# The second batch's preparation, the gates' rows, the bias sums and three router stages, placed at other units of an attention loop

**Trace summary.** How to read it: one execution, slowest core, us unless ns; L and a number is a source line. 1 busy time by engine, 2 the same in 40 slices (tenths; PEclk the granted TensorE clock), 3 DMA queues, 4 the chain that set the end, 5 groups by cost and what they waited for, 6 DMA issues and landing times.

```text
span 250.6 us, 7410 instructions
## 1 busy us (share of the span) xinstructions
PE 207.4 (83%) x2832; PEld 133.3 (53%) x2832; DVE 164.5 (66%) x581; ACT 171.0 (68%) x234; POOL 110.8 (44%) x193
## 2 busy tenths in 40 slices
PE   7769686989999849938697899999989729999960
PEld 3447253444454314413364367757757518999960
DVE  3999677227788663997644885565472466899860
ACT  5546895768998649944697698899999723344420
POOL 7604274550425202401456953373334210777783
PEclk9997999799999979997999999999999975999995
DMA  5933411336880221002245232234141034353332
GB/s 146 211 98 94 130 35 43 98 102 120 208 269 27 96 95 62 3 21 86 90 122 167 77 107 65 65 101 128 56 115 38 3 97 120 84 61 31 35 35 20
DMA packets 29491, 22.32 MB, mean 89 GB/s; under 512 B 3988, under 2 KB 27811, under 8 KB 29448
## 3 DMA queue, kind: packets, MB, share of 16 engines
q1 hardware_dynamic: 25624, 19.09, 27.1%
q0 software_dynamic: 3136, 2.41, 6.3%
q10 hardware_dynamic: 688, 0.26, 0.4%
HBM read 8.13 MB, written 5.34 MB: 54 GB/s over the span
## 4 chain that ended last, share of the span: by engine, by line
PE 58%; DVE 26%; issue 6%; ACT 4%; DMA 2%; POOL 1%; POOLq 1%; SPq 1%; DVEq 0%; ACTq 0%
PE psV L1537 19%; PE psS L1502 10%; PE psS L1621 6%; ACT pbuf L735 4%; PE psM L1703 3%; PE psS L1703 3%; PE psS L1342 2%; PE psM L1567 2%; PE psM L1572 2%; PE psM L1562 2%; PE psM L1362 2%; PE psM L1547 2%; DVE var L813 2%; DVE qkf L981 2%; DMA xt<-in_L_attn_x 2%
## 5 line engine op out<-in xcount | busy, mean ns | idle before, releaser
L735 ACT ACTIVATE pbuf<-psS 128x1024 f32<-128x1024 f32 x144 | 137.2, 1039 | 33.2 <-PE psS L1502 25.0
L600 POOL TENSOR_SCALAR_AFFINE_SELECT pbuf<-pbuf 128x256 f32<-128x256 f32 x128 | 53.3, 439 | 87.6 <-ACT pbuf L735 86.1
L1537 PE MATMUL psV<-pbuf,vz 128*18 128x128 f32 (+1 forms) x1760 | 80.3, 315 | 9.6 <-DVE ots L1073 3.8
L1537 PEld LDWEIGHTS psV<-pbuf,vz 128*18 128x18 f32 x1760 | 45.7, 99 | 37.4 <-issue 23.6
L1502 PE MATMUL psS<-stack 64*128 64x256 bf16 (+3 forms) x480 | 46.5, 302 | 2.6 <-ACT pbuf L735 1.7
L1502 PEld LDWEIGHTS psS<-stack 64*128 64x128 bf16 x480 | 16.6, 95 | 24.6 <-ACT pbuf L735 11.6
L631 POOL DMA_INDIRECT out<-sq,back x16 | 24.9, 1558 | 6.6 <-issue 4.1
L755 ACT ACTIVATE qkn<-psS,b1c 128x128 f32<-128x128 f32 x32 | 10.0, 364 | 16.9 <-PE psS L1621 16.8
L1621 PE MATMUL psS<-xeT,stack 128*128 128x128 f32 x128 | 19.0, 296 | 0.1
L586 POOL DMA_INDIRECT dispatched<-h,slot x14 | 13.9, 993 | 9.2 <-DVE slot L1196 6.0
L1621 PEld LDWEIGHTS psS<-xeT,stack 128*128 128x128 f32 x128 | 17.3, 210 | 0.5 <-DVE xeT L1226 0.5
(11 more groups left out here) (211 smaller groups left out, 283.3 us busy)
## 6 DMA issues: line engine op xcount, KB each, us to landing
stack<-parts SPq DMA_DIRECT2D x90, 64.0 KB, 2.1
stack<-in_L_ffn_w SPq DMA_DIRECT2D x32, 128.0 KB
stack<-spare SPq DMA_DIRECT2D x8, 256.0 KB, 5.4
dispatched<-zeros SPq DMA_DIRECT2D x8, 132.0 KB, 2.2
dispatched_last<-zeros SPq DMA_DIRECT2D x8, 132.0 KB, 2.2
xe<-dispatched SPq DMA_DIRECT2D x4, 264.0 KB, 4.0
out<-xt SPq DMA_DIRECT2D x3, 256.0 KB, 2.5
stack<-dispatched_last SPq DMA_DIRECT2D x2, 264.0 KB, 2.9
```

Of the source, the lines that this page charges most:

```text
L600: ins = nc.gpsimd.affine_select(out=v, in_=v, compare_op=ALU.is_ge, fill=0.0, base=0, pattern=[[0, 2], [1, P]], channel_multiplier=-1)
L735: nc.scalar.activation(pbuf[n % NPB][:, :, :], psS[n % NPS][:, :, :], ACT.Exp).then_inc(s_exp, 1)
L1537: ins = T_.matmul(psV[r0:r0 + 2 * VW, c[0] * P:(c[0] + len(c)) * P], vz[:, b * NT + j, p // 4, p % 2 * 2 + g, z:z + 2 * VW], src[:, at[0]: ...
```

**Starting point.**

| what | before |
| --- | --- |
| median of 3 runs | 252.03 us |
| the profiled execution's own time | 252.39 us |
| span of its profile | 250.6 us |
| busy: PE, ACT, DVE, POOL | 207.4, 171.0, 164.5, 110.8 us |
| the 144 exponentials (ACT): busy, mean of one | 137.2 us, 1039 ns |
| ACT idle before these exponentials | 33.2 us, 25.0 of it released by PE's scores |
| chain that ended last: PE, DVE, issue, ACT | 58%, 26%, 6%, 4% |
| values matmuls (PE psV), 1760 | 80.3 us |
| scores matmuls (PE psS), 480 | 46.5 us |

**Reference program.**

```python
mod = (_silu(c) @ wmod).reshape(B, 6, 1, -1)          # sa, ca, ga, sb, cb, gb
ga, gb = sign(ga) * max(|ga|, 0.25), sign(gb) * max(|gb|, 0.25)
h = layernorm(x) * (1 + ca) + sa
k, q = layernorm(h @ Wk per head), layernorm(h @ Wq per head);  v = h @ Wv
attn = softmax(where(causal, q k^T / sqrt(8), -inf)) @ v
x = x + ga * (attn @ Wo + bo)
h = layernorm(x) * (1 + cb) + sb
# router: logits = h @ router_w, top-1 gate, place in the expert's queue by a running count, capacity 256
# experts: relu(rows @ w1 + b1) @ w2 + b2, scaled by the gate and by gb, added to x at the token's row
```

**Change tried.** The two tables that hang side steps on units get other unit numbers, and so other orders of steps; so do the units at which GpSimd squares batch 1's queries and keys and sends rows of the router to DRAM. No operation is added, removed or altered.

```diff
-    AT = [(60, 0, "turn"), (62, 0, "project"), (64, 0, "rstd"), (66, 0, "centre"), (67, 0, "modulate"),
-          (68, 0, "turn_h"), (70, 0, "logits"), (76, 0, "counts"),
-          (78, 1, "turn"), (80, 1, "project"), (82, 1, "rstd"), (86, 1, "centre"), (88, 1, "modulate"),
-          (90, 1, "turn_h"), (92, 1, "logits"), (96, 2, "turn"), (98, 2, "project"), (100, 1, "counts"),
-          (102, 2, "rstd"), (106, 2, "centre"), (108, 2, "modulate"), (110, 2, "turn_h"), (112, 2, "logits"),
+    AT = [(70, 0, "turn"), (72, 0, "project"), (73, 0, "rstd"), (76, 0, "centre"), (77, 0, "modulate"),
+          (78, 1, "turn"), (80, 0, "turn_h"), (82, 1, "project"), (86, 0, "logits"), (87, 1, "rstd"),
+          (89, 1, "centre"), (91, 1, "modulate"), (92, 0, "counts"), (96, 1, "turn_h"), (98, 2, "turn"),
+          (100, 1, "logits"), (102, 2, "project"), (104, 2, "rstd"), (107, 2, "centre"), (108, 1, "counts"),
+          (111, 2, "modulate"), (112, 2, "turn_h"), (114, 2, "logits"),
           (118, 3, "turn"), (120, 3, "project"), (122, 2, "counts"), (124, 3, "rstd"), (126, 3, "centre"),
           (127, 3, "modulate"), (128, 3, "turn_h"), (130, 3, "logits"), (138, 3, "counts")]
...
-    SIDE = {0: ("parts", 0), 2: ("parts", 1), 3: ("xn", 2), 4: ("b1", 0), 6: ("xT", 2), 10: ("qk", 0), 14: ("qk", 1),
-            16: ("v", 2), 17: ("var", 0), 18: ("xn", 3), 21: ("var", 1), 24: ("xT", 3), 25: ("newton", 2), 27: ("scale", 0),
-            28: ("qk", 2), 29: ("scale", 1), 32: ("parts", 2), 34: ("qk", 3), 36: ("parts", 3), 37: ("var", 2),
-            38: ("v", 3), 40: ("mod", 0), 41: ("var", 3), 42: ("mod", 1), 43: ("newton", 3), 47: ("scale", 2), 51: ("scale", 3),
-            52: ("parts", 4), 56: ("parts", 5), 54: ("rows", 0), 58: ("bias", 0), 59: ("bias", 1)}
-    SQUARES_AT = {14: 0, 18: 1, 32: 2, 38: 3}
+    SIDE = {0: ("parts", 0), 2: ("parts", 1), 9: ("xn", 2), 10: ("b1", 0), 14: ("xT", 2), 16: ("qk", 0), 18: ("qk", 1),
+            20: ("v", 2), 24: ("var", 0), 25: ("var", 1), 27: ("newton", 2), 28: ("mod", 0), 30: ("scale", 0),
+            31: ("scale", 1), 32: ("parts", 2), 35: ("xn", 3), 36: ("parts", 3), 38: ("mod", 1), 39: ("rows", 0),
+            42: ("xT", 3), 45: ("bias", 0), 46: ("qk", 2), 50: ("qk", 3), 52: ("v", 3), 53: ("var", 2), 55: ("var", 3),
+            57: ("newton", 3), 60: ("scale", 2), 61: ("scale", 3), 62: ("parts", 4), 66: ("parts", 5),
+            99: ("bias", 1)}
+    SQUARES_AT = {18: 0, 21: 1, 49: 2, 53: 3}
...
-    SCATTERS = {n: 1 for n in (80, 81, 82, 83, 108, 109, 110, 111, 130, 131, 132, 133)}
+    SCATTERS = {n: 1 for n in (97, 98, 99, 100, 112, 113, 114, 115, 126, 127, 128, 129)}
```

**Estimate beforehand.** ScalarE's exponentials were taken as the floor, with earlier stretches above it because TensorE and ScalarE wait for VectorE's long side steps. The terms sum to -8 us of 252: 244.5 us, 8 times in 10 between 240 and 250.

**Effect.** New time over old: 1.0347, so slower.

The changed kernel takes 262.16 us (median of 10 runs, 258.77 to 265.61) against 254.12 us for the kernel before, run beside it. The ratio of their times, runs in the slower state left out, is 1.0347, with a 95% interval of 1.0283 to 1.0411.

The account below looks back on a forecast made before the run.

Parts of the forecast that it names:

- units 92 to 143: Last stretch, 50.4 us before: stage 1's logits, two counts and a bias sum land there, TensorE already busy for 48.5; +2 us.
- Units 72 to 91: Router stages 0 and 1 interleave there; VectorE gets about 7 us on top of 15.2 in 22.6; +2 us.
- strongest way to the other side: Units 72 to 120: stricter order of interleaved stages stalls TensorE at each step, swallowing the gain; about 254 us; slower: 0.09.
- Units 46 to 71: These units lose the rows, one bias sum and most of router stage 0, dropping from 35.2 towards 29 us; -6.
- units 20 to 45: TensorE sheds two projections and the Newton steps leave the end of round 2, though the gates' rows come in; -3 us.
- Units 0 to 19: The normalisation of batch 1 no longer stands behind the first splits; -3 us.

**Why the prediction was wrong.**

**What decided.** The forecast was a gain of 8 us; the change costs 3.5%. The main cause is the place at which GpSimd sends the router's rows to DRAM: with nothing but the twelve sending units moved 3 or 4 units later, the changed kernel took 255.4 us instead of 262.2, a ratio of 1.0091 to the kernel before instead of 1.0347. GpSimd works through its queue in order. When it reaches a send whose slots VectorE hasn't computed, it stands still (11.5 us in three places in units 92 to 143, against none there before), the masks of the units behind it come late, and TensorE's values wait for the masks.

**The failed step: units 92 to 143, +2 us forecast, +10.4 measured.** The forecast priced what TensorE gets to do there (logits, two counts) and a bias sum on VectorE. GpSimd, busy for 110.8 of 250.6 us before, stands in none of its terms: the waits of its sends were put at nothing without a reason. The diff's last line moved each group of sends to 4 or 5 units behind its counts step, the step that computes the slots; in the kernel before it had been 8 for two of the three groups. With the sends moved back, the same units took 50.9 us, so the forecast work itself costs about 0.5 us and nearly all of the loss there goes with the sends, as waits and as the lower clock behind them (0.82 in the first of the two rounds, 1.00 with the sends moved back). How large it is varies between executions: the medians differ by 6.8 us where these two traces differ by 9.9. Moving only the sends of two stages forward in the kernel before slowed that kernel by 1.2% (0.4 to 2.0%), with 4.7 us of such waits. That is 3.0 us in these units by the traces, against 9.9, with two of the three stages moved, so a short distance alone doesn't explain it: in the changed kernel VectorE also came later to the counts step.

**Units 72 to 91, +2 us forecast, +7.1 measured.** Here the mechanism, more work on VectorE between two steps of TensorE, was right and the size wrong. Two router stages interleave, and TensorE waits 3.8 us for the end of stage 0's chain on VectorE (project, rstd, centre, modulate) before it may turn stage 1, and 3.3 us for the copy of a finished round that stands behind stage 1's chain:

```profile
PE psM L1563 <- DVE h L1150: 3.8, 1, 3.8
```

The forecast added about 7 us of VectorE work to 15.2 in 22.6 us and priced it at +2. VectorE's busy time rose by only 4.5 us (to 19.6), yet the units took 7.1 longer, because this work comes in chains with TensorE's next step behind each. With the sends moved back, moving stage 1's chain behind the copy as well made these units 2.8 us shorter and the following round 6.2 us longer, so that the kernel stayed at 254.6 us. The forecast had named this as its strongest way to the other side (the interleaved stages stall TensorE between units 72 and 120 and swallow the gain, about 254 us). With the sends moved back that is what is left: the trace gains 6.1 us up to unit 71 and loses 6.9 in units 72 to 91, and the kernel takes 255.4. The stalls were at two steps, though, and not at each.

**Units 46 to 71, -6 us forecast, -3.6 measured; units 20 to 45, -3 forecast, -2.5 measured.** Right in kind. In units 46 to 71 the trace of the change doesn't settle the size: two other executions with the same tables up to there took 29.9 and 28.5 us instead of 31.6 (-5.3 and -6.7), TensorE having the same waits in all three and granted clocks of 0.94, 1.00 and 0.89. What left these units, router stage 0, was not gone: it now stands in units 72 to 91, where TensorE waits 3.8 us for the end of its chain. In units 20 to 45 all three traces agree (29.5 to 29.6 us). There the Newton steps did leave the end of the round, but the gates' rows took their place, and TensorE still waited 2.6 us for the copy of the round, against 3.3 before.

**Units 0 to 19, -3 us forecast, +0.5 measured.** Three traces with the new preparation give 30.7 to 32.2 us here and three with the old one 30.4 to 32.0, so there was no gain. The normalisation of batch 1 no longer holds TensorE up at unit 6 (2.4 us before), as forecast, but TensorE only ran sooner into the next wait. The timeline of TensorE in the changed kernel (start, length, line, operation, idle before and its releaser):

```profile
51.35 1.04 PE L1503 MATMUL psS<-stack 64*128 64x512 bf16 x4 [3.62 <-DMA stack<-parts]
...
58.19 0.63 PE L1538 MATMUL psV<-pbuf,vz 128*18 128x128 f32 x16 [1.63 <-POOL pbuf L601]
```

The queue of DMA transfers in the changed kernel at that time:

```profile
41.23 16.19 SPq L416 DMA_DIRECT2D stack<-parts  x24
```

Unit 20's scores need the second half of batch 0's queries and keys, and its 24 transfers start when the second split into bf16 parts is done (41.2 us). That split did not move earlier (40.1 us in the kernel before), so the time saved was spent waiting for DMA: 3.6 us at this place (3.6 to 4.0 in the three traces with the new preparation), where TensorE of the kernel before, arriving later, has no wait for a transfer. The second line is the mechanism of the sends once more: the first squares of batch 1's queries and keys, now two units behind their projection instead of four, kept GpSimd waiting 8.4 us for VectorE, the masks behind them followed without a gap, and TensorE waited 1.6 us for one. All three traces with the new preparation show that wait and none with the old one.

**What to carry to other kernels.**

When a step moves in a schedule, list every engine's queue that has an instruction waiting for it, and look at what stands behind that instruction: an engine that is idle half the time still delays the critical one if its next instruction is stuck behind a wait. A distance in units between producer and consumer is only good for as long as the producer's own queue is on time, so check it again whenever work is put ahead of the producer. When rounds of two traces are compared, look at the granted clock of each first: the same steps took 28.5 to 31.6 us here. And a removed wait is worth only the time up to the next one, here a DMA that did not start any sooner.

**What the hardware showed that was not expected.**

A wait of TensorE can cost more than its length, because its clock may be lower after it. In the changed kernel the 2.25 us wait for a mask was followed by some 6 us in which 32 values matmuls took 1.91 us instead of 1.07, and the window from 163 to 168 us has a granted clock of 0.58, a mix of the half level (1.2 GHz) and the full one (2.4 GHz). The Trainium skill ("TensorE: Matmul & The Clock Gate", Part 1) says that the default state of this clock is throttled, that activity releases the throttle, and that there are two levels; the rows here agree. The half rate does not follow every wait, though. In the kernel with the sends moved back, TensorE waited 3.25 us for the copy of the round that ends at unit 91, and the matmuls right behind it ran at full speed (1.07 us for 32):

```profile
149.92 1.07 PE L1538 MATMUL psV<-pbuf,vz 128*18 128x128 f32 x32 [3.25 <-DVE ots L1074]
```

In the changed kernel the wait of 3.27 us at the same place was followed by the half rate (1.91 us at 150.66). Why the two differ is not shown.

Each send of a tile's rows keeps GpSimd busy for about 1 us, and lands 2.5 us after its issue (median; 2.3 to 3.9). The Trainium skill ("Perfetto Trace Analysis", the section on the DMA instruction of GpSimd) says that the profiled length of such an instruction is the making of its descriptors and not the moving of the data. The two numbers agree with that. So four sends take some 4 us of GpSimd's queue, with masks behind them, even when their slots are ready.
